# Rows of a weight chunk dealt out to the 16 DMA engines in turn, in an eight-core logic-tower kernel

### What is the reference?

```python
e = jnp.stack([tbl_f[ids[:, f]] for f in range(8)], axis=1)      # 512 x 8 x 1024, gathered rows
x_not = jnp.take(e, not_idx, axis=1)                             # fields 2, 3
t = jnp.tanh(relu(x_not @ Wn1 + bn1) @ Wn2 + bn2)
iv = e.at[:, not_idx, :].set(t)
# pair_fuse: v = concat(first, second); relu(v @ W1 + b1) @ W2 + b2
and_out = pair_fuse(and_pairs, Wa1, ba1, Wa2, ba2)               # two pairs, W1 is 2048 x 1024
or_out = pair_fuse(or_pairs, Wo1, bo1, Wo2, bo2)                 # one pair
z = (and_out.sum(1) + or_out.sum(1) + (fields in no pair).sum(1)) / count
h = jnp.maximum(concat([z, dense_ctx]) @ W_top1 + b_top1, 0)     # 1040 -> 512
h = jnp.maximum(h @ W_top2 + b_top2, 0)                          # 512 -> 256
y = h @ W_top3
```

### What does the change do?

Destination partition p = 8e + a of a chunk now receives row 16a + e of the chunk in device memory; before it received row p. The array in device memory is as before. A contraction over the 128 partitions of a weight tile thus sees the features in another order, and the activations have to be in the same one. For the gathered rows ScalarE copies the first half and VectorE the second half into a new buffer `spread_rows` with the features permuted, and TensorE turns that buffer. For layer outputs the evacuation by ScalarE, which was there before, writes in the permuted order. Some places in the order of work are moved, and `h2_w3` shares the memory of `pair_rows`.

```diff
-PAIR_TURN_AT, PAIR_KEEP_AT = (5, 9, 11), (10, 14, 17)
+PAIR_SPREAD_AT, PAIR_TURN_AT, PAIR_KEEP_AT = (8, 11, 13), (6, 9, 11), (11, 14, 17)
...
+        spread_rows = sb("spread_rows", [P, 2, H])
...
+        def spread(to):
+            return to.rearrange("p (k e a) -> p k a e", e=ENGINES, a=P // ENGINES)
+
+        def in_order(rows):
+            return rows.rearrange("p (k a e) -> p k a e", e=ENGINES, a=P // ENGINES)
...
-                to, chunk = w_raw[:, c % RAW_SLOTS, :, :], weights[c].rearrange("p (k n) -> p k n", k=4)
+                to, chunk = w_raw[:, c % RAW_SLOTS, :, :], weights[c].rearrange("(a e) (k n) -> e a k n", e=ENGINES, k=4)
                 if c not in LOADED_APART:
                     sp.dma_start(to, chunk).then_inc(raw_in[c % RAW_SLOTS], 16)
...
-                nc.scalar.activation(out_rows[:, NTH[s, half] % 2, 0:n], accumulator(s, half), ACT.Copy)\
+                to, rows = out_rows[:, NTH[s, half] % 2, 0:n], accumulator(s, half)
+                if s != T1:
+                    to, rows = spread(to), in_order(rows)
+                nc.scalar.activation(to, rows, ACT.Copy)\
                     .then_inc(evacuated, 1)
...
+            def spread_first(g):
+                act.wait_ge(rows_in[g], 16)
+                if g >= 2:
+                    act.wait_ge(pair_turned, 2 * (g - 2)) if g > 2 else act.wait_ge(not_turned, 2)
+                rows = not_rows[:, :] if g == 0 else pair_rows[:, g - 1, :]
+                nc.scalar.activation(spread(spread_rows[:, g % 2, 0:H // 2]), in_order(rows[:, 0:H // 2]), ACT.Copy)\
+                    .then_inc(spread_act, 1)
...
+            def spread_second(g):
+                dve.wait_ge(rows_in[g], 16)
...
+                V.tensor_copy(spread(spread_rows[:, g % 2, H // 2:]), in_order(rows[:, H // 2:])).then_inc(spread_dve, 1)
...
-                pe.wait_ge(rows_in[g + 1], 16)
+                pe.wait_ge(spread_act, g + 2)
+                pe.wait_ge(spread_dve, g + 2)
...
-                        ins = turn(pair_rows[:, g, at:at + P], EMB_BANK + half, k)
+                        ins = turn(spread_rows[:, (g + 1) % 2, at:at + P], EMB_BANK + half, k)
```

More of the change, by code:

```diff
@@ L21 @@
 D1, D2, DENSE = 512, 256, 16
+ENGINES = 16
 N1, N2, A1, O1, A2, O2, T1 = range(7)
@@ L130, in tower @@
         w3_rows = sb("w3_rows", [P, P])
-        h2_w3 = sb("h2_w3", [P, P])
+        h2_w3 = pair_rows[:, 0, 0:P]
         y_part = sb("y_part", [P, 1])
@@ L174, in tower @@
         not_hi, not_lo = sem("not_hi"), sem("not_lo")
+        spread_act, spread_dve = sem("spread_act"), sem("spread_dve")
         evacuated, turned = sem("evacuated"), sem("turned")
@@ L229, in _ @@
                 else:
-                    sp.dma_start(to[:, 0:2, :], chunk[:, 0:2, :]).then_inc(raw_in[c % RAW_SLOTS], 16)
-                    sp.dma_start(to[:, 2:4, :], chunk[:, 2:4, :]).then_inc(second_in[c], 16)
+                    sp.dma_start(to[:, 0:2, :], chunk[:, :, 0:2, :]).then_inc(raw_in[c % RAW_SLOTS], 16)
+                    sp.dma_start(to[:, 2:4, :], chunk[:, :, 2:4, :]).then_inc(second_in[c], 16)
             sp.dma_start(w2[:, :, :], w_top2).then_inc(w2_in, 16)
@@ L301, in or_operand @@
                                      .rearrange("p o k b -> p (o k) b"), ACT.Copy).then_inc(or_ready, 1)
+            def spread_first(g):
[5 more added lines that the diff above has]
+                    .then_inc(spread_act, 1)
             slot_reg = []
             for n in range(PIECES):
+                if n == 2:
+                    spread_first(0)
+                if n in PAIR_KEEP_AT:
+                    g = PAIR_KEEP_AT.index(n)
+                    for half in range(2):
+                        act.wait_ge(pair_turned, 2 * g + half + 1)
+                        nc.scalar.activation(xt[:, 3 + 2 * g:5 + 2 * g, k_half(half), :].rearrange("p j k b -> p k j b"),
+                                             bank(EMB_BANK + half).rearrange("p k (j b) -> p k j b", j=2), ACT.Copy)\
+                            .then_inc(pair_kept, 1)
+                if n in PAIR_SPREAD_AT:
+                    spread_first(PAIR_SPREAD_AT.index(n) + 1)
                 if n == 3:
@@ L319, in _ @@
                             .then_inc(spare_kept, 1)
[L320 to L326, removed]
                 if n == 10:
@@ L487, in z_turned @@
                                        in1=not_rest[:, k_half(half), :], op0=ALU.mult, op1=ALU.add).then_inc(z_ready, 1)
+            def spread_second(g):
+                dve.wait_ge(rows_in[g], 16)
+                if g >= 2:
+                    dve.wait_ge(pair_turned, 2 * (g - 2)) if g > 2 else dve.wait_ge(not_turned, 2)
+                rows = not_rows[:, :] if g == 0 else pair_rows[:, g - 1, :]
+                V.tensor_copy(spread(spread_rows[:, g % 2, H // 2:]), in_order(rows[:, H // 2:])).then_inc(spread_dve, 1)
             slot_reg = []
             for n in range(PIECES):
+                if n == 2:
+                    spread_second(0)
+                if n in PAIR_SPREAD_AT:
+                    spread_second(PAIR_SPREAD_AT.index(n) + 1)
                 if n == 3:
@@ L535, in _ @@
             dve.wait_ge(w3_kept, 1)
-            V.scalar_tensor_tensor(out=h2_w3[:, :], in0=PS[:, TOP2_BANK, 0:P], scalar=0.0, in1=w3_rows[:, :],
+            V.scalar_tensor_tensor(out=h2_w3, in0=PS[:, TOP2_BANK, 0:P], scalar=0.0, in1=w3_rows[:, :],
                                    op0=ALU.max, op1=ALU.mult, accum_out=y_part[:, :]).then_inc(y_summed, 1)
@@ L652, in _ @@
             pe.wait_ge(squares, 2)
-            pe.wait_ge(rows_in[0], 16)
             for half in range(2):
+                if half == 0:
+                    pe.wait_ge(spread_act, 1)
+                else:
+                    pe.wait_ge(spread_dve, 1)
                 for k in range(4):
                     at = P * (4 * half + k)
-                    ins = turn(not_rows[:, at:at + P], TURN_BANK + half, k)
+                    ins = turn(spread_rows[:, 0, at:at + P], TURN_BANK + half, k)
                 ins.then_inc(not_turned, 1)
```

### Where does the old version spend its time?

How to read it: one execution, slowest core, us unless ns; L and a number is a source line. 1 busy time by engine, 2 the same in 40 slices (tenths; PEclk the granted TensorE clock), 3 DMA queues, 4 the chain that set the end, 5 groups by cost and what they waited for, 6 DMA issues and landing times.

```text
span 127.8 us, 1485 instructions; the slowest of 8 cores (124.6 to 127.8 us)
## 1 busy us (share of the span) xinstructions
PE 106.1 (83%) x539; PEld 70.1 (55%) x539; DVE 59.9 (47%) x105; ACT 52.1 (41%) x76; POOL 7.3 (6%) x15
## 2 busy tenths in 40 slices
PE   6980299985595979999989999999989696793993
PEld 6980288764384858888868863343243131140771
DVE  1847059907537998999999994000000000010101
ACT  1232076624999799799994011030110000101040
POOL 4457000000000000000000000000000000000000
PEclk9997569999999999999999999999999999999999
DMA  1999999999999999999999999999999999999600
GB/s 25 232 255 299 313 316 346 310 340 358 369 321 339 349 344 331 346 331 341 336 339 303 330 344 346 287 328 339 331 336 333 351 328 350 336 250 339 249 28 0
DMA packets 6406, 38.48 MB, mean 301 GB/s; under 512 B 993, under 2 KB 993, under 8 KB 2432
## 3 DMA queue, kind: packets, MB, share of 16 engines
q1 hardware_dynamic: 5618, 36.20, 84.7%
q0 software_dynamic: 576, 2.10, 6.2%
q10 hardware_dynamic: 206, 0.10, 0.3%
HBM read 38.40 MB, written 0.00 MB: 301 GB/s over the span
## 4 chain that ended last, share of the span: by engine, by line
DMA 49%; PE 32%; ACT 8%; issue 6%; POOL 2%; DVE 1%; SPq 0%; ACTq 0%; POOLq 0%
DMA w_raw<-weights 49%; PE PS L625 13%; PE PS L642 12%; ACT w_part L274 5%; PE PS L576 3%; PE PS L544 2%; DVE w_part L440 1%; ACT or_x L299 1%; POOL not_rows L243 1%; ACT xt L324 1%; PE PS L711 1%; ACT out_rows L282 1%; POOL xt L239 1%; PE PS L560 1%; PE PS L682 1%
## 5 line engine op out<-in xcount | busy, mean ns | idle before, releaser
L440 DVE TENSOR_TENSOR w_part<-w_raw,w_part 128x1024 fp32r<-128x1024 f32 x32 | 37.5, 1218 | 10.8 <-ACT w_part L274 10.8
L274 ACT ACTIVATE w_part<-w_raw 128x1024 fp32r<-128x1024 f32 x32 | 32.6, 1052 | 11.9 <-DMA w_raw<-weights 11.8
L282 ACT ACTIVATE out_rows<-PS 128x512 f32<-128x512 f32 (+1 forms) x12 | 6.7, 559 | 44.9 <-PE PS L642 37.6
L625 PE MATMUL PS<-w_part,and_x 128*128 128x512 f32 x96 | 22.5, 392 | 0.0
L625 PEld LDWEIGHTS PS<-w_part,and_x 128*128 128x128 f32 x96 | 17.9, 188 | 3.7
L625 PE MATMUL PS<-w_part,not_h 128*128 128x512 f32 x48 | 12.3, 402 | 2.9 <-DVE not_h L513 2.9
L642 PE MATMUL PS<-w_raw,or_x 128*64 128x512 f32 x64 | 14.4, 597 | 0.0
L625 PE MATMUL PS<-w_part,not_x 128*128 128x512 f32 x48 | 11.9, 400 | 0.0
L625 PEld LDWEIGHTS PS<-w_part,not_h 128*128 128x128 f32 x48 | 8.6, 188 | 5.2 <-DVE not_h L513 3.6
L486 DVE SCALAR_TENSOR_TENSOR z<-PS,small,not_rest 128x256 f32<-128x256 f32 x2 | 1.0, 483 | 21.6 <-PE PS L576 21.6
L625 PEld LDWEIGHTS PS<-w_part,not_x 128*128 128x128 f32 x48 | 9.0, 193 | 2.1 <-DVE not_x L503 0.2
(11 more groups left out here) (94 smaller groups left out, 72.6 us busy)
## 6 DMA issues: line engine op xcount, KB each, us to landing
w_raw<-weights SPq DMA_DIRECT2D x31, 1024.0 KB, 12.4
w_raw<-weights SPq DMA_DIRECT2D x6, 512.0 KB, 17.0
w<-w_top SPq DMA_DIRECT2D x1, 512.0 KB, 18.2
xt<-biases ACTq DMA_DIRECT2D x2, 28.0 KB
pair_rows<-table,row_at POOLq DMA_INDIRECT x3, 17.6
aux_x<-aux ACTq DMA_DIRECT2D x1, 36.0 KB
int_in<-ints SPq DMA_DIRECT2D x1, 18.0 KB, 2.1
cst<-consts ACTq DMA_DIRECT2D x1, 7.0 KB, 5.8
```

Source lines behind the costliest of these rows:

```text
L274: nc.scalar.activation(w_part[:, n % W_SLOTS, 0], raw_piece(n), ACT.Copy).then_inc(w_hi, 1)
L282: nc.scalar.activation(out_rows[:, NTH[s, half] % 2, 0:n], accumulator(s, half), ACT.Copy)\
L440: V.tensor_tensor(w_part[:, n % W_SLOTS, 1], raw_piece(n), w_part[:, n % W_SLOTS, 0].bitcast(FP32), ALU.subtract).then_inc(w_lo, 1)
L625: ins = nc.tensor.matmul(accumulator(s, half), x_part, w_part[:, n % W_SLOTS, part, kk, :], start=(n, kk, i) == (0, 0, 0), stop=False, ski ...
```

### How long did it take before?

| what | value |
|---|---|
| time, median of 3 runs | 130.0 us (129.74 to 130.72) |
| the profiled execution | 129.6 us, span of the slowest core 127.8 us |
| spans of the cores | 124.6 to 127.8 us |
| PE busy | 106.1 us (83%) |
| DVE busy, ACT busy | 59.9 us (47%), 52.1 us (41%) |
| weights' queue q1 | 36.20 MB in 5618 packets |
| chain that ended last | DMA 49%, PE 32%, ACT 8%, issue 6% |

### What did the forecast say?

The weight stream was taken as the bound; reads some 2% faster would save about 2 us of the 98 us from 20 to 118 us, with added copies not reaching the end: 128.3 us, range 124.8 to 131.3 us.

### Did it help?

The kernel now needs 38.6% more time.

The changed kernel takes 179.21 us (median of 4 runs, 177.92 to 181.55) against 130.08 us (median of 4, 129.74 to 130.72): 49 us or 38% more. The ratio from fast runs alone is 1.386, with a 95% interval of 1.378 to 1.395. The profiled execution is the longest of the four, 181.55 us; in it the spans of the cores run from 159.5 to 179.7 us.

What follows compares the result with a forecast made beforehand.

Steps and rivals of the forecast that it cites:

- What bounds the kernel: From 20 to 120 us the weight stream bounds it: DMA engines 97 to 101% busy at 326 to 337 GB/s.
- Bytes and packets stay the same: In the weight reads, only address order changes: 16 neighbouring rows, 128 KB together, raising the rate some 2%, about 2 us.
- The way to a slower kernel: In the weight reads, neighbouring rows meet in one memory part: rate down 2%, 132.3 us; slower by over 1%, chance 0.19.
- What the change adds is cheap: Eight copies, mostly 20 to 40 us: 2.2 us on ScalarE, about as much on VectorE; delays do not reach the end.
- How much of a faster rate would reach the end: From 60 us on, TensorE, busy 19.66 of 20 us, would let through only part of a 5 us gain.

### Why was the prediction wrong?

The forecast was 128.3 us (124.8 to 131.3), two per cent faster, and gave slower by over 1% a chance of 0.19. Measured: 179.21 us, 38% more than the kernel before. The main cause is the way in which the changed read is described to the DMA engines, a source of 16 x 8 rows for a destination of 128: with it the engines, though full, move some 228 GB/s in place of some 340. With that one line changed in the kernel before, it took 180.38 us beside 131.91; with the same two-level form at near addresses in the straight order, 176.56 us beside 130.98.

- **What bounds the kernel** was right: the weight stream, before (DMA share 0.97 to 1.01 of the stretches between 20 and 120 us) and after (1.01 to 1.02).
- **"Bytes and packets stay the same"** was right, 5618 packets and 36.20 MB on the queue in both. The step that failed comes right behind it: that with bytes and packets unchanged only the order of the addresses in memory could move the rate. It put the form of the transfer at nothing, without a reason. From rates of 287 to 369 GB/s at full engines it was concluded that the limit lies partly in the memory, and from this that the rate would rise by 2%. It was also taken as given that each engine reads eight neighbouring rows before and every sixteenth row after, which no row showed. The rate fell by a third, and the addresses that were tried had no part in it. In the two-level form the rows of neighbouring blocks of eight partitions were put 8, 9, 16 and 64 KB apart: 180.38, 181.26, 178.02 and 178.21 us. In the flat form, one dimension of 128 rows, the kernels had rows touching, 9 KB apart and 128 KB apart: 130.98 to 133.68 us (the kernel before), 128.8 us and 131.69 us.
- **The way to a slower kernel** that was named, 132.3 us by engines that meet in the same part of the memory, had the same fault: an address mechanism, of 2%. Its 132.3 us also lay above the stated range, which ended at 131.3 us. The loss was about twenty times as large and of another kind. A hint was in the trace of before: over half of the 8 KB packets took exactly 309 ns, a floor, which is 16 x 8192 B / 0.309 us = 424 GB/s in all. The order of the addresses did not move it: the median was 309 ns with rows 9 KB and 128 KB apart too. After, the median was 584 ns and the range from the 5th to the 95th percentile 520 to 649 ns, about twice that floor.
- **"What the change adds is cheap"** was wrong in two numbers, though it didn't decide. A permuting copy of 128x512 was put at ScalarE's evacuation, 0.56 us, and took 1.12 to 1.23 us on the slowest core. The evacuations, said to take "somewhat longer" and given no price, came to 999 ns in the mean with the smaller ones among them, against 559: 5.3 us more on ScalarE. VectorE's copies were near the estimate, 0.62 to 0.68 us. And it was held that no such delay reaches the end since 10 us of reads are queued. With all of the change but the read order the kernel took 137.92 us beside 131.91 (the median of its eight cores' spans 130.45 us beside 126.2), and the DMA engines' share fell to five and six tenths for a while in the middle. In the changed kernel this is hidden behind the slow reads: 180.38 us with the reads changed alone, 179.21 with all of it. So had the rate stayed as it was, this part would have cost some 4 to 6 us, by a single run, and not nothing.
- **How much of a faster rate would reach the end** was judged from one row for too long a stretch: TensorE was said to be busy for 19.66 of 20 us "from 60 us on", but from 100 to 120 us it was busy for 14.36. As the rate fell, nothing hung on it.

What makes the two-level transfer slow is shown only as far as this: it isn't the addresses, the packets are as many and as large as before, and nearly every one takes longer, most about twice the floor. The traces also show that the destination is carried in another shape, `dst_num_elem=[1,128]` in all six kernels with a two-level source and `[128,1]` in the kernel before and the three others with a flat source of 128 rows. The likely reason is on the destination's side. The Trainium skill (SBUF — State Buffer, "Door 1: The DMA port swizzle") says that DMA enters SBUF through 16 ports, that four neighbouring partitions, such as 0 to 3, share one, and that the four lying 32 above them, 32 to 35, are on the same port. In DMA: Bandwidth & Descriptors, "The descriptor swizzle", it says that in a 1 MiB transfer to 128 partitions each engine writes just the eight partitions of one port, for instance 0 to 3 and 32 to 35. If a two-level source keeps the engines from being dealt out so, and engine e gets partitions 8e to 8e + 7 instead, then 16 engines in step write through eight of the 16 ports at a time, two to a port. A packet would take 2 x 309 = 618 ns, an estimate from that page's map and the floor measured here, and the rate would be half of 424, 212 GB/s. The records after agree with that roughly (median 584 ns, 223 to 237 GB/s), and so does the kernel that wrote every eighth partition in transfers of 16 rows: by the page those partitions lie in eight ports, and its engines, full from 20 to 60 us, moved 242 GB/s. Some of it does not fit so well. A third of the packets on the slowest core took more than 618 ns. And from 100 to 140 us one core of the changed kernel read at 282 GB/s with full engines, and one at 306 GB/s in the two-level kernel with blocks 16 KB apart, so there the engines would have had to be out of step. Which engine wrote which partition is in none of these traces, and no kernel was run that changed the partitions alone; so this remains an explanation that fits in the main, not one that was shown. By it, the premise of the change, that each engine had taken eight rows in a run, would not have been true of the kernel before either.

### What carries over to other kernels?

Before a transfer's pattern is changed, look at both sides as the instruction will carry them: between 20 and 60 us, 128 rows against 128 rows ran at 338 to 341 GB/s whatever the pitch (8, 9 or 128 KB), 16 x 8 rows against 128 mostly at 228 to 238. If another order of rows is wanted, lay the data out anew in device memory and keep the flat form: with rows 128 KB apart it took 131.69 us beside 130.98. Look at how long single packets take, and not only at the share of busy time: here the median went from 309 to 584 ns at a full share. Time such a read alone, before any of the work that it makes necessary: here the change of the read alone, put into the kernel before, shows the whole loss (180.38 us beside 131.91).

### What did the runs show of the hardware that was not expected?

- A full DMA share says nothing of the rate: 1.01 to 1.02 at 223 to 242 GB/s, and on one core at 282, and 1.01 at 337 GB/s.
- At these distances it made no difference where in device memory the rows lie: flat transfers with rows 8, 9 and 128 KB apart gave 129 to 134 us on all 8 cores at once.
- A two-level transfer takes SyncE 0.54 us to issue, a flat one 0.33 us; one of 16 rows to every eighth partition 0.59 us. With 128 KB in each of these the DMA share fell from 1.02 before 60 us to 0.76 behind it, and SyncE's queue had 83% of the chain.
- ScalarE took about double for a copy whose writes lie 32 B apart, 1.12 to 1.23 us for 128x512 in float32 against 0.60 us for the evacuation of that size with its writes in order; VectorE's copy in the same pattern took 0.62 to 0.68 us.
- TensorE's granted clock was 0.83 to 0.91 in the mean on the changed kernel's cores, against 0.97 to 1.00 before, with matmuls of 512 columns up to 1116 ns against 592 at full clock. It was not what set the time: the chain gave PE 8%. Nor does a lower clock come with waits for data alone: with flat reads of rows 128 KB apart one core had 0.81 from 60 to 100 us, where TensorE was busy for all of the 40 us, and that kernel took 131.69 us.
